# Attention row maxima turned by DMA as three bf16 parts, and two projections per group instead of four

### What is the reference?

```python
q, k, v = (split_heads(x @ W.T) for W in (Wq, Wk, Wv))    # 8 heads of 16
scores = einsum('bhqd,bhkd->bhqk', q, k) / sqrt(16)
scores = scores + log(adjacency + 1e-06)[:, None]
attn = softmax(scores, axis=-1)
x = layernorm(x + (attn @ v, heads joined) @ Wo.T + bo)
# then: 5 steps of a gated graph network (m = h @ weight[l]; agg = A^T m; GRU cell),
# a graph convolution scaled by degrees, and a two-layer network on (1 + eps) x + adj x
x = layernorm(x + gated(x)); x = layernorm(x + conv(x)); x = layernorm(x + mlp(x))
```

### What does the change do?

The heads are laid out as the weights have them, eight heads of 16 rows, so one query and one key projection serve a group. The keys are copied twice, each time with the rows of the other set multiplied by zero (`of_set`). The row maxima are split into three bf16 parts by four scalar-form operations on VectorE, laid in 32-wide blocks and transposed by a DMA; a bf16 product of minus ones with the transposed parts opens each bank's accumulation ahead of the second scores. The one rows and the subtraction from the queries are gone. Centring the tail weights takes two operations fewer, the warm-up tile is 128 columns wide and read four times. The orders of all engines' steps and the table of banks are new.

```diff
 "sync":   + turn_parts:t.r (8 of them, ahead of or among the first turn_state); load_qk_weights before load_turned:0,
             load_gru_weights third
-        load_turned:0 load_qk_weights:0 load_qk_weights:0.1 load_attention_weights:0 load_turned:1 load_tail_weights:0
-        load_group:0 load_turned:2 load_gru_weights:0 load_adj:0 load_group:1 load_group:3 load_adj:1 load_group:2
+        load_qk_weights:0 load_turned:0 load_gru_weights:0 load_turned:1 load_group:0 load_attention_weights:0
+        load_tail_weights:0 turn_parts:0 load_turned:2 turn_parts:0.1 load_group:1 load_group:2 turn_parts:1 load_adj:0
 "tensor":
-        warm_up:0 project:0.0 project:0.1 project:0.2 query_rows:0.0 project:0.3 project_values:0 warm_up:0.1
-        turn_maxima:0.0 query_rows:0.1 key_rows:0.0 project:1.0 project:1.1 project:1.2 turn_maxima:0.1 query_rows:1.0
+        warm_up:0 project:0 project:0.1 warm_up:0.1 input_product:0 query_rows:0 input_product:0.1 input_product:0.2
+        project:1 query_rows:0.1 project:1.1 project_values:0 query_rows:1 key_rows:0 input_product:0.3
 ...
+            def turn_parts(t, r):
+                sp.wait_ge(parts_sb.sem, parts_sb.after(t, r + 1))
+                if t >= PAIR:
+                    sp.wait_ge(st_ps.sem, st_ps.after(t - PAIR, r + 1))
+                sp.dma_start_transpose(part_rows[t % PAIR][r][:],
+                                       parts[t % PAIR][r][:].rearrange("p g j w -> p (g j w)")).then_inc(part_rows_sb[r][t].sem, 16)
 ...
-            def queries(t, r):
+            def queries(t, _):
-                act.activation(qT[t % PAIR][r][:], place("qk", t, 2 * r)[:], ACT.Copy,
+                act.activation(qT[t % PAIR][:], place("qk", t, 0)[:], ACT.Copy,
                                scale=float(dh) ** -0.5).then_inc(q_sb.sem, 1)
 ...
             def keys(t, r):
-                act.activation(kT[t % PAIR][r][:], place("qk", t, 2 * r + 1)[:], ACT.Identity,
-                               bias=one_rows[:]).then_inc(k_sb[t], 1)
+                act.activation(kT[t % PAIR][r][:], place("qk", t, 1)[:], ACT.Copy,
+                               scale=of_set[:, r:r + 1]).then_inc(k_sb[t], 1)
 ...
+            def make_sets(t, _):
+                dve.wait_ge(ident_made, 1)
+                dve.tensor_reduce(of_set[:], ident[:].rearrange("p (j r d) -> p r j d", r=SETS, d=dh), AX_XY,
+                                  ALU.add).then_inc(sets_made, 1)
+                dve.memset(minus_ones[:], -1.0).then_inc(minus_made, 1)
 ...
-            def lower_queries(t, r):
-                dve.wait_ge(m_ps.sem, m_ps.after(t, r + 1))
-                dve.tensor_tensor(qT[t % PAIR][r][:], qT[t % PAIR][r][:], place("m", t, r)[:],
-                                  ALU.subtract).then_inc(lower_sb.sem, 1)
+            def split_maxima(t, r):
+                top, rest, part = (a[t % PAIR][r] for a in (greatest, left_over, parts))
+                dve.wait_ge(blank_made, PAIR * SETS)
+                dve.wait_ge(max_sb.sem, max_sb.after(t, (r + 1) * SET))
+                if t >= PAIR:
+                    dve.wait_ge(part_rows_sb[r][t].sem, part_rows_sb[r][t].after(t - PAIR))
+                link(dve.scalar_tensor_tensor(part[:, :, :, 0], top[:], 1.0, top[:], ALU.mult, ALU.max))
+                dve.scalar_tensor_tensor(rest[:], top[:], 1.0, part[:, :, :, 0], ALU.mult, ALU.subtract)
+                link(dve.scalar_tensor_tensor(part[:, :, :, 1], top[:], 1.0, part[:, :, :, 0], ALU.mult, ALU.subtract))
+                dve.scalar_tensor_tensor(part[:, :, :, 2], rest[:], 1.0, part[:, :, :, 1], ALU.mult,
+                                         ALU.subtract).then_inc(parts_sb.sem, 1)
 ...
-            def project(t, i):
-                r, which = divmod(i, 2)
+            def project(t, which):
-                pe.matmul(dst[:], w_qk[r][:, which * P:(which + 1) * P], xT[t % PAIR][:], start=True,
+                pe.matmul(dst[:], w_qk[:, which * P:(which + 1) * P], xT[t % PAIR][:], start=True,
                           stop=True).then_inc(qk_ps.sem, 1)
 ...
-            def turn_maxima(t, r):
-                dst = take("m", t, r)
-                pe.wait_ge(max_sb.sem, max_sb.after(t, (r + 1) * SET))
-                turn(dst, lambda g: maxima[t % PAIR][:, r, g].rearrange("p j w -> p (j w)"), m_ps)
 ...
+            def key_rows(t, r):
+                dst = [take("st", t, r * SET + j) for j in range(SET)]
+                pe.wait_ge(q_sb.sem, q_sb.after(t))
+                pe.wait_ge(k_sb[t], r + 1)
+                pe.wait_ge(minus_made, 1)
+                pe.wait_ge(part_rows_sb[r][t].sem, part_rows_sb[r][t].after(t))
+                for j, d in enumerate(dst):
+                    pe.matmul(d[:], minus_ones[block_of(j)], part_rows[t % PAIR][r][block_of(j)].rearrange("p g n -> p (g n)"),
+                              start=True, stop=False)
+                scores(dst, kT[t % PAIR][r], qT[t % PAIR], st_ps, False)
```

More of the change, by code:

```diff
@@ L12 @@
 AX_X = mybir.AxisListType.X
+AX_XY = mybir.AxisListType.XY
 CORES = 8
@@ L42 @@
 ROWS = P // SET
+PARTS = 3
 BY_POOL = 2
@@ L59 @@
[L59 to L63, removed]
@@ new lines @@
+        inverse_deviation:0.2 inverse_root_degree:3 inverse_deviation:1.1 last_residual:0 inverse_deviation:2.1
+        scale_rows:3 inverse_deviation:1.2 inverse_deviation:2.2 inverse_deviation:3.1 last_residual:1
+        inverse_deviation:3.5 inverse_deviation:0.3 last_norm:0 inverse_deviation:3.2 last_residual:2
+        inverse_deviation:1.3 last_norm:1 last_residual:3 inverse_deviation:3.6 inverse_deviation:2.3 last_norm:2
+        inverse_deviation:3.3 last_residual:3.1 inverse_deviation:3.7
@@ new lines @@
+        update_gate:3.1 state_high:0.4 sums_high:1.3 candidate:3.1 update_gate:2.2 hidden_half:1.3 state_high:3.2
+        reset_gate:1.3 candidate:2.2 update_gate:1.3 sums_high:0.4 state_high:2.3 candidate:1.3 hidden_half:0.4
+        sums_high:3.2 reset_gate:0.4 update_gate:0.4 state_high:1.4 hidden_half:3.2 reset_gate:3.2 candidate:0.4
+        update_gate:3.2 sums_high:2.3 candidate:3.2 hidden_half:2.3 sums_high:1.4 state_high:3.3 reset_gate:2.3
+        update_gate:2.3 hidden_half:1.4 candidate:2.3 reset_gate:1.4 update_gate:1.4 sums_high:3.3 hidden_half:3.3
@@ new lines @@
+        maxes:0.1 maxes:0.2 maxes:0.3 weight_range:0.1 split_maxima:0 maxes:0.4 maxes:0.5 maxes:0.6 maxes:0.7
+        weight_range:0.2 split_maxima:0.1 maxes:1 maxes:1.1 maxes:1.2 maxes:1.3 centre_tail:0 weigh:0 weigh:0.1
+        split_maxima:1 weigh:0.2 weight_range:0.3 weigh:0.3 maxes:1.4 maxes:1.5 maxes:1.6 weight_range:0.4 maxes:1.7
+        weight_range:0.5 sums_inverse:0 row_greatest:0 tail_consts:0 halve_biases:0 normalise:0 greatest_weight:0
+        split_maxima:1.1 sums_inverse:0.1 weigh:1 normalise:0.1 weigh:1.1 maxes:2 maxes:2.1 maxes:2.2 maxes:2.3
@@ new lines @@
+        before_tanh:0.3 sums_low:3.1 old_state:0.3 renew:0.3 new_state:0.3 gated:2.2 gated:3.1 before_tanh:3.1
+        old_state:3.1 sums_low:1.3 renew:3.1 new_state:3.1 before_tanh:2.2 old_state:2.2 degrees:3 gated:1.3 renew:2.2
+        new_state:2.2 sums_low:0.4 before_tanh:1.3 old_state:1.3 renew:1.3 new_state:1.3 sums_low:3.2 gated:0.4
+        before_tanh:0.4 old_state:0.4 gated:3.2 renew:0.4 before_tanh:3.2 old_state:3.2 sums_low:2.3 renew:3.2
+        new_state:3.2 new_state:0.4 make_ident16:0 sums_low:1.4 gated:2.3 add_gru:0 before_tanh:2.3 old_state:2.3
@@ new lines @@
+        statistics:0.1 renew:2.3 new_state:2.3 sums_low:3.3 shifted:0.1 gated:1.4 before_tanh:1.4 old_state:1.4
+        gated:3.3 renew:1.4 before_tanh:3.3 old_state:3.3 new_state:1.4 renew:3.3 new_state:3.3 sums_low:2.4
+        add_second:0 add_gru:1 gated:2.4 before_tanh:2.4 statistics:1.1 old_state:2.4 renew:2.4 new_state:2.4
+        shifted:1.1 sums_low:3.4 add_gru:2 statistics:2.1 gated:3.4 shifted:2.1 add_second:1 before_tanh:3.4
+        old_state:3.4 renew:3.4 new_state:3.4 add_second:2 add_gru:3 statistics:3.1 add_gru:3.1 statistics:3.5
@@ new lines @@
+        hidden_r:3 input_r:3 input_z:3 input_n:3 neighbours:1.2 hidden_z:1.2 hidden_n:1.2 hidden_r:1.2 neighbours:0.3
+        input_r:1.2 input_z:1.2 hidden_n:0.3 input_n:1.2 hidden_r:0.3 neighbours:2.2 hidden_z:0.3 input_r:0.3
+        input_z:0.3 input_n:0.3 hidden_n:2.2 neighbours:3.1 hidden_n:3.1 hidden_r:2.2 input_r:2.2 hidden_r:3.1
+        input_r:3.1 hidden_z:3.1 input_z:3.1 input_n:3.1 neighbours:1.3 hidden_n:1.3 hidden_z:2.2 input_z:2.2
+        input_n:2.2 hidden_r:1.3 input_r:1.3 hidden_z:1.3 input_z:1.3 neighbours:0.4 input_n:1.3 hidden_n:0.4
@@ new lines @@
+        hidden_z:0.4 hidden_r:0.4 input_r:0.4 neighbours:3.2 input_z:0.4 hidden_n:3.2 hidden_r:3.2 input_n:0.4
+        input_r:3.2 hidden_z:3.2 input_z:3.2 input_n:3.2 neighbours:2.3 hidden_r:2.3 hidden_n:2.3 hidden_r:1.4
+        neighbours:1.4 hidden_z:2.3 input_r:2.3 input_z:2.3 turn_last:0 input_n:2.3 hidden_n:1.4 input_r:1.4
```

(113 more changed lines are left out.)

265 lines of the change are left out of this document (108 added, 157 removed).

### What does the profiler show before the change?

How to read it: one execution, slowest core, us unless ns; L and a number is a source line. 1 busy time by engine, 2 the same in 40 slices (tenths; PEclk the granted TensorE clock), 3 DMA queues, 4 the chain that set the end, 5 groups by cost and what they waited for, 6 DMA issues and landing times.

```text
span 204.3 us, 4945 instructions; the slowest of 8 cores (202.2 to 204.3 us)
## 1 busy us (share of the span) xinstructions
PE 190.2 (93%) x1716; PEld 117.7 (58%) x1716; DVE 163.2 (80%) x376; ACT 154.2 (75%) x330; POOL 99.5 (49%) x126
## 2 busy tenths in 40 slices
PE   7999999999999999999999999999998799798861
PEld 2565567777777655565554454544554476676640
DVE  0279999989899898898979998999999965765231
ACT  2127487798968999789898979898869599955631
POOL 6000747572972679744324265136223742787631
PEclk9999999999999999999999999999999999999997
DMA  3739900100140233311562251425110600003110
GB/s 115 216 114 238 300 15 3 51 5 3 25 134 5 51 29 76 55 33 20 103 55 55 50 106 24 79 51 105 23 29 0 56 0 2 0 0 94 41 50 26
DMA packets 27975, 12.44 MB, mean 61 GB/s; under 512 B 21552, under 2 KB 26032, under 8 KB 27952
## 3 DMA queue, kind: packets, MB, share of 16 engines
q1 hardware_dynamic: 27952, 12.14, 27.2%
HBM read 5.85 MB, written 1.05 MB: 34 GB/s over the span
## 4 chain that ended last, share of the span: by engine, by line
PE 71%; DVE 7%; ACT 7%; issue 6%; DMA 4%; POOL 3%; POOLq 0%; DVEq 0%; ACTq 0%; SPq 0%
PE bank L1300 27%; PE bank L1236 9%; PE bank L1220 7%; PE bank L1176 6%; PE bank L1181 5%; DMA hn<-h 4%; PE bank L1269 4%; PE bank L1342 4%; PE bank L1388 3%; PE bank L1200 3%; ACT squares L772 2%; POOL h L671 2%; ACT w_in L691 2%; PE bank L1194 2%; PE bank L1380 2%
## 5 line engine op out<-in xcount | busy, mean ns | idle before, releaser
L1300 PE MATMUL bank<-agg,w_in 128*128 128x512 f16 x180 | 45.2, 379 | 0.0
L671 POOL TENSOR_TENSOR h<-hT,h 128x512 f16<-128x512 f32 x20 | 23.1, 1159 | 44.6 <-ACT h L796 44.4
L1300 PE MATMUL bank<-h,w_hh 128*128 128x512 f16 x180 | 44.8, 379 | 0.0
L666 POOL TENSOR_TENSOR e<-e,adj_eps 128x512 f32<-128x512 f32 x16 | 20.5, 1297 | 26.5 <-ACT adj_eps L709 16.4
L1300 PEld LDWEIGHTS bank<-h,w_hh 128*128 128x128 f16 x180 | 16.8, 98 | 17.8 <-DVE hT L1097 0.5
L1300 PEld LDWEIGHTS bank<-agg,w_in 128*128 128x128 f16 x180 | 16.5, 98 | 17.8 <-issue 2.7
L967 DVE TENSOR_REDUCE maxima<-bank 128x4 f32<-128x512 f32 x32 | 20.6, 680 | 1.9 <-PE bank L1236 1.9
L1077 DVE SCALAR_TENSOR_TENSOR bank<-bank,unscale,hn 128x512 f32<-128x512 f32 x20 | 15.1, 756 | 3.0 <-PE bank L1300 2.6
L1220 PE MATMUL bank<-xT,w_qk 128*128 128x512 f32 x32 | 16.8, 644 | 0.1
L827 ACT ACTIVATE hn<-bank,w_gru 128x512 f32<-128x512 f32 x20 | 13.6, 685 | 3.9 <-DVE bank L1077 3.7
L808 ACT ACTIVATE bank<-bank,b_half,half_unscale 128x512 f32<-128x512 f32 x20 | 14.9, 747 | 1.9 <-PE bank L1300 1.9
(11 more groups left out here) (130 smaller groups left out, 402.6 us busy)
## 6 DMA issues: line engine op xcount, KB each, us to landing
xT<-in_x_T SPq DMA_DIRECT2D x4, 256.0 KB, 3.1
x<-in_x SPq DMA_DIRECT2D x4, 256.0 KB, 7.4
adjT<-in_adj_T SPq DMA_DIRECT2D x4, 256.0 KB, 8.5
adj<-in_adj SPq DMA_DIRECT2D x4, 256.0 KB, 6.3
out<-x SPq DMA_DIRECT2D x3, 256.0 KB, 2.6
w_tail<-in_tail SPq DMA_DIRECT2D x1, 457.5 KB, 6.1
w_gru<-in_gru SPq DMA_DIRECT2D x1, 387.0 KB, 7.0
w_l<-in_L_weight_T SPq DMA_DIRECT2D x1, 320.0 KB, 5.2
```

Source lines behind the costliest of these rows:

```text
L666: pool.tensor_tensor(ev, ev, adj_eps[t % PAIR][:], ALU.mult).then_inc(prob_sb[1].sem, 1)
L671: pool.tensor_tensor(h16[t % LANES][:, 1, cols], hT[t][:, cols], h16[t % LANES][:, 0, cols], ALU.subtract).then_inc(hlo_sb[t], 1)
L1300: ins = pe.matmul(dst[:, 0:CW], w(a)[:, cols], state(b), start=(start and n == 0), stop=(stop and n == 2))
```

### How fast was the old version?

| | |
|---|---|
| time, median of 3 | 205.84 us (205.26 to 206.02) |
| the profiled execution: its time, and the span of its slowest core | 206.18 us, 204.3 us |
| spans of the eight cores | 202.2 to 204.3 us |
| busy: TensorE, its weight loads, VectorE, ScalarE, GpSimd | 190.2, 117.7, 163.2, 154.2, 99.5 us |
| busy between 20 and 60 us: TensorE, VectorE, ScalarE | 40.0, 38.0, 30.9 us |
| DMA share between 0 and 30 us, and between 30 and 50 us | 0.56 to 0.62, 0.02 to 0.10 |
| chain that ended last | TensorE 71%, VectorE 7%, ScalarE 7%, issue 6%, DMA 4%, GpSimd 3% |

### What was expected?

The prediction took TensorE to bound the attention stage, with VectorE nearly full. From 205.8 us it took 5.5 us gained over the stage and added 1 us for the DMA turn and late first scores: about 201.3 us, range 197 to 206.

### Did it help?

Run time went up by 6.0%.

The changed kernel takes 219.02 us (median of 4 runs, 217.24 to 219.11) beside 205.93 us for the kernel before in the same runs: a ratio of 1.0603, 95% interval 1.0522 to 1.0684. It is 13.1 us slower where 4.5 us faster was forecast.

What follows compares the result with a forecast made beforehand.

Steps and rivals of the forecast that it cites:

- Projections fall from 16 to 8, 6.9 us.: TensorE, attention stage: eight projections fewer at 0.86 us each in the chain save 6.9 us.
- The transposes of the maxima: TensorE, attention stage: dropping 32 transposes, 5.0 us of busy time, saves about 4 us of its time.
- 4 to 8.5 us less: TensorE, attention stage: net saving after fewer projections, no transposes of the maxima and the added bf16 products.
- A set of bf16 products costs 0.3 to 0.9 us.: TensorE, attention stage: four added products per set, together 2.4 to 6.9 us, nearer the low end.
- VectorE gains 32 small operations, about as much as the 5.4 us it loses; it stays as full.: VectorE, attention stage: small operations replace eight subtractions of 678 ns, so TensorE's saving can't all be had.
- TensorE bounds the stage, so its saving comes off the end as long as VectorE isn't given more.: Attention stage, 20 to 60 us: waits run through never-idle TensorE; 5.5 us gained over the stage.
- The 1 us charged for a late start of the first scores: Start of attention: first sets meet the DMA queue during loads, an input product precedes the first scores; costs 1 us.
- The strongest way to the other side is that the turned maxima come late, 208 us.: Attention sets: maxima turned by DMA behind loads slip 1 us per set, 8 us; slower by over 0.5% had chance 0.12.

### Why was the prediction wrong?

It said 201.3 us (197 to 206), faster than 205.8 us; the kernel took 219.0 us, 6.0% slower.

The main cause of the slowdown is the form of the four split operations, not their number. They read two tensors from SBUF, and such an operation on VectorE stood still while one of GpSimd's 1.27 us multiplications ran: operations of 0.2 us took 0.8 to 1.4 us, up to four in a row, one per GpSimd instruction. With operations of the same number and size that read one SBUF tensor the kernel took 208.8 us (ratio 1.012 instead of 1.060), and with GpSimd made to wait twice until a split was done, VectorE's work untouched, it took 211.1 us (1.022). So about 10 of the 13 us go with the second SBUF operand.

Point by point:

- "Projections fall from 16 to 8, 6.9 us." Right as a cost: their busy time went from 16.8 to 9.9 us, part of it at the lower clock. The transposes of the maxima, 5.0 us of busy time, are gone too. In the run whose splits read one SBUF tensor, TensorE was busy for 184.3 us instead of 190.2 us, inside the "4 to 8.5 us less" of the prediction: TensorE's side of the sum was sound.
- "A set of bf16 products costs 0.3 to 0.9 us." In the trace the scores of a set start 0.21 to 0.23 us after the start of its products at full clock, 1.8 us for the eight sets; slightly cheaper than the low end.
- "VectorE gains 32 small operations, about as much as the 5.4 us it loses; it stays as full." This is the step that failed. Unheld they cost 8 x 0.86 = 6.9 us in records, not far off. With the holds they cost 15.2 us on the profiled core and 12.1 us on the fastest core, and older operations, which now fell under GpSimd's instructions, took 7.4 us more (shifts 3.3 and 0.8, input weights 1.2, adjacency 1.1, a scaling in the tail 1.0): VectorE's busy time went from 163.2 to 178.1 us. The prediction priced each engine's list alone and never laid GpSimd's timeline beside VectorE's.
- "TensorE bounds the stage, so its saving comes off the end as long as VectorE isn't given more." The condition was the whole matter. VectorE was busy for 38.0 of 40 us in a stretch where TensorE showed 40.0, and a held chain of 4 us there turned into TensorE idle for 2.8 and 3.9 us. Around the idle time the granted clock was lower, with a mean of 0.66 over 40 to 50 us, where the eight records of a value projection took 1.9 us instead of the 1.1 us of the kernel before.
- The saving was not had even with the whole lowering gone. With the whole lowering left out (no split, no DMA transpose, no bf16 product) the kernel took 204.8 us, 0.7% under the one before; TensorE's busy time between 10 and 90 us was 5.6 us less and VectorE's the same. VectorE had lost the subtraction there, but its older operations were still held: the small shifts and the input weights alone took about 5.5 us more than in the kernel before, and TensorE's longest wait for VectorE, 2.2 us, stood behind two of them. So no run shows what TensorE's saving is worth with VectorE free of holds. That VectorE's list bounds the stage fits this, but was not shown; leaving out the unheld split operations (about 0.7 us a set) gained nothing, with TensorE then waiting 3.5 us for the DMA instead of 2.4 us.
- The 1 us charged for a late start of the first scores. Measured: they start at 9.8 us in the middle of the cores instead of 8.9 us.
- "The strongest way to the other side is that the turned maxima come late, 208 us." The direction was given a chance of 0.12, and the mechanism was the wrong one: TensorE waited 1.1 us for the transposed maxima in the changed kernel. With no split at all, the transpose by DMA and its bf16 product are worth 3.7 us (208.5 us with them, 204.8 us without), so this term is real, but under a third of the 13 us.

What stays open: with the holds of the split gone, 1.2% remain. The DMA transpose and its product account for more than that against the kernel without lowering, but the new order of steps, which all the experiments keep, was not run with the old arithmetic, and most holds of older operations stay in every run. Making GpSimd wait until VectorE was through with the GRU input weights freed two of them and changed nothing measurable (209.0 us against 208.8 us), as GpSimd's own work then came last.

### What carries over to other kernels?

Before adding small VectorE operations to a full stage, look at what they read: operations with two SBUF tensors were held for up to the length of a GpSimd instruction, a chain of four of them for four such instructions, and scalar operations from one SBUF tile to another were held too (0.42 us became 1.31 us). Write such a step as a reduction, or read one side from PSUM, or place it where GpSimd is idle. Holding back GpSimd with two waits cost less here than holding VectorE (211.1 us against 219.0 us), until GpSimd itself came last. And compare the smallest and largest duration of a line, not its mean: 222 and 1275 ns in one line name the cause that 507 ns hides.

### What did the runs show of the hardware?

- A VectorE operation of 128x16 elements with two SBUF inputs took 0.18 to 0.23 us alone and up to 1.36 us under GpSimd's multiplications, also where both inputs were the same tensor. A reduction of the same size took 0.17 to 0.22 us in every one of 32 executions on the slowest core. The holds and the free reductions agree with what the Trainium skill ("SBUF — State Buffer", section "Who interferes with whom") states of two SBUF inputs and of reductions.
- When GpSimd's instructions stood back to back, each held operation of VectorE ended within 0.1 us after one of them, and the next one was held again by the next. The reverse also happens: two multiplications of GpSimd, 2.50 us together as a rule, took 3.46 us beside VectorE's product of the input weights and comparison of the adjacency.
- VectorE operations with one input in PSUM and one in SBUF ran at their usual length beside GpSimd (673 ns for the multiplication by the adjacency, 674 ns before).
- Four bf16 products on different blocks of 32 rows, 512 columns each, delayed what followed by 0.22 us together, as much as one full product of 512 bf16 columns adds to a run of them (0.86 us for four).
- The spread over the cores grew from 2 to 7 us: when the engines meet differs from core to core.
